# Rotary attention with per-tile residual sums and squares, a gate with tokens on partitions, and another engine order for the sorted experts, in a two-layer decoder on one Trainium2 core

## The chip, the cores and the metric

The program runs on one core of one Trainium2 chip. The metric is device time in microseconds (us) of one launch, the median of several runs. Engines: TensorE (PE, matmuls; PEld is its weight load), VectorE (DVE), ScalarE (ACT), GpSimd (POOL), SyncE (SP, which here only starts DMAs). Each engine runs its own instruction list in order; they meet at semaphores.

## The reference

The input is 16 tiles of 128 tokens with 256 features, float32. Six stages follow each other, each of the form x = layernorm(x + stage(x)). The change touches the third, the rotary attention of layer 0 and the experts that follow it:

```
h = rms(x, ln_w)                              # x * rsqrt(mean(x*x) + 1e-5) * w
q, k, v = h @ wq, h @ wk, h @ wv              # 32 heads, 8 key heads, 64 each, rotary
x = x + softmax(causal(q k^T / 8)) v @ wo     # this x is X1 below
h = rms(x, ff_ln_w)
logits = h @ wg                               # 16 experts
topv, topi = top_k(logits, 4); gate = softmax(topv)
y = (silu(h w1[e]) * (h w3[e])) @ w2[e]       # for the 4 experts e of each token
x = x + sum(gate * y)
```

## The kernel before

X is the residual stream in on-chip memory (16 tiles of 128 x 256), X1 a second array of that shape. Each stage is a block: inside, the engines run freely, and a block ends when all of them have reached its end.

**Rotary attention** (`rope_attention`, with `diff` false) runs 64 steps, four head groups g for each tile i. `groups` unrolls two tiles, loops over i = 2 to 15, and then drains the pipeline with T = 16, the lag being five steps. In every engine `step(i, g, on)` lists its work of one step. ACT ends step g = 0 with `square_x` (L1099, the sum of squares of a tile of X for the first norm), VectorE multiplies it out in `mean_square` (L1163) and GpSimd takes the root by a power of -1/2 (`rstd_x`, L1372). `residual` (L1211, step g = 0) writes X1 of tile i - 2 as attention output plus X. TensorE runs the mask matmuls (L926), scores (L933), transposes (L961), the value product (L949) and the projections (L147).

**Gate** (`turn_and_gate`) is a block of its own with J = 4 groups of four tiles. ACT squares the 16 tiles of X1 (L1488), VectorE makes the means (L1542) and adds X1 to X (L1544), GpSimd takes the roots (L1530), VectorE scales into a two-buffer `xs` (L1550), TensorE transposes (L1564), ACT copies to hT (L1495), and TensorE multiplies with the 16 gate columns as the stationary operand and 512 tokens moving (L1572), so that the logits lie with experts on partitions. ACT copies them (L1501), TensorE transposes them back in 16 pieces (L1585), ACT copies them out (L1515). Between the roots GpSimd multiplies the rows with the norm weights (`rows`, L1524); SP stores each group (L1773) and then starts the six loads of the next attention (L140, L3256). `moe_route` (from L1663) follows.

**Sorted experts** (`moe_sparse`) walks over 47 slot tiles of 256 tokens, one expert each. `walk` writes out the first and last three bodies; the loop holds four. Body s does the following, each engine in its written order:
- TensorE: transposes of tile s+1 (L1839), up products of s (24 matmuls, L1852), down products of s-1 (12 matmuls, L1865).
- ACT: high part of the hidden values of s-1 (`a_hi`, L1879), high part of x of s+1 (`x_hi`, L1885), scaled output of s-2 (`y`, L1893, two instructions), high part of the down weights of s (`down_hi`, L1901), of the up weights of s+1 (`up_hi`, L1908), silu of s (L1914).
- VectorE: `a_lo` (L1924), routing gates (L1932, L1938), `x_lo` (L1942), `down_lo` (L1947), `up_lo` (L1953), product of silu and up (`prod`, L1958). Each lo subtracts the hi from the full value.
- GpSimd: starts the gathers, two for rows (L1814) and one for an expert's weights (L1756, into one of four buffers). The weights of expert e wait for `down_lo` of e-4.

Of the kernel before, what the change touches and what calls it, by code (L numbers as in the profile page):

```python
# [19 lines left out]
P = 128  # L20
# [819 lines left out]
def rope_attention(chip, L, prefetch):  # L840
# [63 lines left out]
    with nc.Block() as block:  # L904
# [137 lines left out]
        def _(act):  # L1042
# [68 lines left out]
            def step(i, g, on):  # L1111
# [14 lines left out]
                else:  # L1126
# [31 lines left out]
        def _(dve):  # L1158
            def mean_square(i):
                dve.wait_ge(*x_sq(i + 1))  # L1160
                if not isinstance(i, int) or i:
                    dve.wait_ge(*x_rs(i))
                nc.vector.tensor_scalar(B.xms[:, 0:1], B.xss[:, 0:1], 1.0 / D, LN_EPS, ALU.mult,  # L1163
                                        ALU.add).then_inc(x_ms.sem, 1)

# [135 lines left out]
            def step(i, g, on):  # L1301
# [27 lines left out]
                else:  # L1329
# [22 lines left out]
            if not diff:  # L1352
                mean_square(0)
                scale_x(0)
# [14 lines left out]
        def _(pool):  # L1369
# [32 lines left out]

            def step(i, g, on):
# [13 lines left out]
                if on(0):  # L1417
# [38 lines left out]
    else:  # L1456
        made.update({x_sq: T + 1, x_ms: T + 1, x_rs: T + 1})
# [4 lines left out]
def turn_and_gate(chip, src, hT, wg, E, out, loaded, n_loads, rms_vec=None, sync=None):  # L1462
# [3 lines left out]
    nc, B, X = chip.nc, chip.bufs, chip.X  # L1466
    staged, turned, copied, sq, ms, rs = chip.turn
    lT_ready, lT_proj, l_turned = chip.gate
    rms = rms_vec is not None
    lT = chip.lT  # L1470
    J = T // 4
    logits_bank = chip.banks[6]
    xs = B.work[:, :].rearrange("p (b t d) -> p b t d", b=2, t=4)

    with nc.Block() as block:

        if sync is not None:
            @block.sync
            def _(sp):
                sync(sp)  # L1480

        @block.scalar
        def _(act):
            def square(j):
                for t in range(4 * j, 4 * j + 4):
                    if t:
                        act.wait_ge(*sq(t))
                    nc.scalar.activation(B.junk[:, 0:D], src[:, t, :], ACT.Square,  # L1488
                                         accum_out=B.ssall[:, t:t + 1]).then_inc(sq.sem, 1)

            def copy(j):
                act.wait_ge(*turned(j + 1))
                for k in range(KT):
                    scale = chip.vecs[:, rms_vec + k:rms_vec + k + 1] if rms else 1.0
                    a = nc.scalar.activation(hT[:, k, j * GW:(j + 1) * GW], chip.banks[2 * (j % 2) + k][:, :],  # L1495
                                             ACT.Copy, scale=scale)
                a.then_inc(copied.sem, 1)

            def copy_logits(j):
                act.wait_ge(*lT_proj(j + 1))  # L1500
                nc.scalar.activation(lT[0:E, j * GW:(j + 1) * GW], chip.banks[4 + j % 2][0:E, :],  # L1501
                                     ACT.Copy).then_inc(lT_ready.sem, 1)

            if rms:
                square(0)
                square(1)
            for j in range(J):
                copy(j)
                if rms and j + 2 < J:
                    square(j + 2)  # L1510
                if j > 0:
                    copy_logits(j - 1)
            copy_logits(J - 1)
            act.wait_ge(*l_turned(1))
# [3 lines left out]
        @block.gpsimd  # L1518
        def _(pool):
            if rms:  # L1520
                def rows(j):
                    pool.wait_ge(*staged(j + 1))
                    pool.wait_ge(*chip.summed(j + 1))
                    nc.gpsimd.tensor_tensor(src[:, 4 * j:4 * j + 4, :], xs[:, j % 2, :, :],  # L1524
                                            chip.ln_row[:, :].unsqueeze(1).broadcast_to([P, 4, D]),
                                            ALU.mult).then_inc(chip.rows_made.sem, 1)

                for j in range(J):
                    pool.wait_ge(*ms(j + 1))
                    nc.gpsimd.tensor_tensor(B.rall[:, 4 * j:4 * j + 4], B.vall[:, 4 * j:4 * j + 4],  # L1530
                                            chip.mhalf[:, 0:4], ALU.pow).then_inc(rs.sem, 1)
                    if j > 0:
                        rows(j - 1)
                rows(J - 1)

        if rms:
            @block.vector
            def _(dve):
                for j in range(J):
                    ts = slice(4 * j, 4 * j + 4)  # L1540
                    dve.wait_ge(*sq(4 * j + 4))
                    nc.vector.tensor_scalar(B.vall[:, ts], B.ssall[:, ts], 1.0 / D, LN_EPS,  # L1542
                                            ALU.mult, ALU.add).then_inc(ms.sem, 1)
                    nc.vector.tensor_tensor(X[:, ts, :], X[:, ts, :], src[:, ts, :], ALU.add).then_inc(chip.summed.sem, 1)  # L1544
                    dve.wait_ge(*rs(j + 1))
                    if j >= 2:
                        dve.wait_ge(*turned(j - 1))
                        dve.wait_ge(*chip.rows_made(j - 1))
                    for t in range(4):
# [1821 lines left out]
```

## Time and profile before

| | |
|---|---|
| median of 3 runs | 2508.27 us (2503.47 to 2511.82) |
| the profiled execution | 2510.77 us |
| its span in the trace | 2509.0 us |
| PE, DVE, ACT, POOL busy, share of the span | 89, 75, 67, 35% |

A timeline line reads: start in us, length in us, engine, line of the kernel, operation, output <- inputs, shapes, how many; in brackets the idle time of the engine before it, and who ended that. Consecutive instructions on an engine overlap a little in the trace, so a cadence is taken from start to start. A windows line reads: stretch, its length, then for PE, PEld, DVE, ACT and POOL the busy time and (in parentheses) the instructions, then the granted TensorE clock as a share of full speed, the busy share of the DMA engines, and GB/s. Steady parts of the three stages are 640 to 1160 us (attention), 1171 to 1200 us (gate), and 1257 to 1494 us (experts).

### The profile page before, as it was taken

The page shows a single profiled execution, that of the slowest core. Times are in us where ns is not written, and L with a number is a line of the kernel's source. Part 1 is how long each engine was busy: PE and PEld are TensorE (multiplying, and loading weights), DVE is VectorE, ACT ScalarE, POOL GpSimd, SP SyncE. Part 2 cuts the span into 40 slices and gives each one's busy share as a digit, 9 for nine tenths or more (in the row PEclk, how much of TensorE's full clock was granted, in tenths as well). Part 3 has the DMA queues.
Part 4 walks back from the last instruction along what each step waited for, and adds up shares of the span by engine and source line. Part 5 has one row for each costly group of instructions (what it writes and reads, how often), then busy time and mean ns, then how long its engine had stood idle before and what let it go on. Part 6 is the DMA issues. An engine that isn't in the chain of part 4 may idle for free. (4 is left out here: it accounts for less than half of the span.)

```text
span 2509.0 us, 52053 instructions
## 1 busy us (share of the span) xinstructions
PE 2220.6 (89%) x16110; PEld 1884.4 (75%) x16110; DVE 1880.5 (75%) x4861; ACT 1683.1 (67%) x5927; POOL 874.2 (35%) x1044
## 2 busy tenths in 40 slices
PE   2359999997799999997499985999999989999987
PEld 1238898996677777775299983888888779999965
DVE  5947888886777777776777776899999847777743
ACT  4558898986566666665167765888888846666631
POOL 1334565552322222223255534555554201111100
PEclk9569999998899999999599997999999989999988
DMA  6140000000000000000477763111111010000001
GB/s 230 39 129 12 15 15 16 15 10 2 1 1 0 0 0 0 0 0 18 159 252 250 248 187 95 18 19 19 19 18 16 1 45 8 6 6 6 4 1 34
DMA packets 62701, 119.83 MB, mean 48 GB/s; under 512 B 9692, under 2 KB 49896, under 8 KB 60456
## 3 DMA queue, kind: packets, MB, share of 16 engines
q0 software_dynamic: 24912, 63.84, 9.9%
q1 hardware_dynamic: 37720, 55.17, 6.2%
q8 instruction: 32, 0.52, 0.1%
q14 instruction: 37, 0.30, 0.0%
HBM read 100.70 MB, written 18.28 MB: 47 GB/s over the span
## 5 line engine op out<-in xcount | busy, mean ns | idle before, releaser
L1076 ACT ACTIVATE p<-bank,nm 128x128 f32<-128x128 f32 x896 | 319.6, 387 | 72.6 <-DVE nm L1262 72.6
L1419 POOL TENSOR_TENSOR work<-work 128x512 f32<-128x512 f32 x128 | 162.4, 1269 | 521.2 <-DVE work L1242 521.2
L147 PE MATMUL bank<-weights_b_r,qko_r 128*128 128x256 f32 x1792 | 289.1, 290 | 0.0
L147 PEld LDWEIGHTS bank<-weights_b_r,qko_r 128*128 128x128 f32 x1792 | 242.8, 192 | 15.7 <-issue 15.3
L147 PE MATMUL bank<-weights_a_r,qko_r 128*128 128x256 f32 x1280 | 235.7, 307 | 1.4 <-DVE qko_r L1256 1.4
L147 PE MATMUL bank<-weights_a_r,xT_hi 128*128 128x512 f32 (+1 forms) x512 | 204.6, 400 | 10.5 <-DVE xT_lo L1177 4.0
L1262 DVE TENSOR_REDUCE nm<-bank 128x4 f32<-128x512 f32 x256 | 164.9, 686 | 61.2 <-PE bank L933 61.2
L1076 ACT ACTIVATION_READ_ACCUMULATOR p<-bank,nm 128x1 f32 x896 | 203.8, 228 | 0.0
L147 PEld LDWEIGHTS bank<-weights_a_r,qko_r 128*128 128x128 f32 x1280 | 180.3, 191 | 17.1 <-issue 15.1
L147 PE MATMUL bank<-weights_b_r,xT_hi 128*128 128x256 f32 (+1 forms) x640 | 191.8, 337 | 0.7 <-ACT qko L1065 0.7
L933 PEld LDWEIGHTS bank<-qko 64*128 64x128 f32 x2048 | 124.3, 187 | 52.7 <-issue 51.9
L1852 PE MATMUL bank<-weights_a_r,qko_r 128*128 128x256 f32 x1128 | 149.4, 290 | 11.9 <-DVE qko_r L1953 11.9
L1852 PEld LDWEIGHTS bank<-weights_a_r,qko_r 128*128 128x128 f32 x1128 | 139.8, 194 | 22.9 <-DVE qko_r L1953 16.9
L1056 ACT ACTIVATE qko_r<-bank 128x512 fp32r<-128x512 f32 x128 | 76.6, 598 | 115.9 <-PE bank L949 58.7
L933 PE MATMUL bank<-qko 64*128 64x128 f32 x2048 | 148.8, 285 | 0.5 <-ACT qko L1066 0.5
L147 PE MATMUL bank<-weights_a_r,xT_lo 128*128 128x512 f32 (+1 forms) x384 | 140.5, 366 | 0.0
L492 ACT ACTIVATE p<-bank,nm 128x128 f32<-128x128 f32 x256 | 90.5, 365 | 73.2 <-DVE nm L604 73.2
L147 PEld LDWEIGHTS bank<-weights_b_r,xT_hi 128*128 128x128 f32 x640 | 116.8, 195 | 21.9 <-issue 11.1
L405 PE MATMUL bank<-work,weights_a 128*128 128x128 f32 x1024 | 129.5, 281 | 1.2 <-ACT qko L516 0.7
L147 PE MATMUL bank<-pT_r,ctx_r 128*128 128x512 f32 x384 | 121.2, 424 | 4.3 <-DVE pT_r L587 4.3
L405 PEld LDWEIGHTS bank<-work,weights_a 128*128 128x128 f32 x1024 | 123.0, 196 | 1.8 <-ACT qko L516 1.0
L792 POOL TENSOR_TENSOR rqs<-stat_e,mhalf 128x4 f32<-128x4 f32 x64 | 65.2, 1018 | 163.6 <-DVE stat_e L629 163.6
(496 smaller groups left out, 6602.0 us busy)
## 6 DMA issues: line engine op xcount, KB each, us to landing
moe_out<-work SPq DMA_DIRECT2D x47, 256.0 KB, 2.7
weights_b<-l0a_wg_in SPq DMA_DIRECT2D x1, 2304.0 KB, 10.6
X<-x_in SPq DMA_DIRECT2D x1, 2048.0 KB, 17.9
weights_a<-l0x_wq_in SPq DMA_DIRECT2D x1, 2048.0 KB, 12.4
weights_a<-l0x_wo_in SPq DMA_DIRECT2D x2, 1024.0 KB, 19.2
weights_b<-l0f_wq_in SPq DMA_DIRECT2D x1, 2048.0 KB, 7.9
weights_a<-l0f_wo_in SPq DMA_DIRECT2D x1, 2048.0 KB, 14.0
moe_rows<-X SPq DMA_DIRECT2D x4, 512.0 KB, 3.0
```

The costliest lines, as they stand in the source:

```text
L147: mm = nc.tensor.matmul(out, x, y, start=(first and n == 0), stop=(last and n == len(ops) - 1), **kw)
L405: mm = nc.tensor.matmul(PQ[:, b * P:(b + 1) * P], W["wq"].whole[:, t, c], B.xT32[:, t * P:(t + 1) * P], start=(t == 0), stop=(t == KT - 1))
L492: e = nc.scalar.activation(B.p[:, h % 2, 0, b * P:(b + 1) * P], PS[:, b * P:(b + 1) * P], ACT.Exp, bias=B.nm[:, b:b + 1], scale=sc, accum_ ...
L792: nc.gpsimd.tensor_tensor(B.rqs[:, (g - 1) % 2, :], B.stat_e[:, 4:8], chip.mhalf[:, 0:4], ALU.pow).then_inc(q_rs.sem, 1)
L933: mm = nc.tensor.matmul(PSs[a][:, b * P:(b + 1) * P], B.qT[lo:hi, h % 2, b * P:(b + 1) * P], B.kT[lo:hi, h % 2, k * P:(k + 1) * P], start= ...
L1056: nc.scalar.activation(B.oT[0][:, (g - j) % 2, :], PO[:, :], ACT.Copy).then_inc(oT_high.sem, 1)
L1076: e = nc.scalar.activation(p_buf(h, a)[:, b, :], PSs[a][:, b * P:(b + 1) * P], ACT.Exp, bias=B.nm[:, j:j + 1], accum_out=B.sums[:, h, j:j ...
L1262: nc.vector.tensor_reduce(B.nm[:, 4 * a:4 * a + 4], PSs[a][:, :].rearrange("p (b k) -> p b k", b=4), AX.X, ALU.max, negate=True).then_inc( ...
L1419: nc.gpsimd.tensor_tensor(B.qr[:, :], B.t1[:, :], B.t2[:, :], ALU.add).then_inc(q_roped.sem, 1)
L1852: mm = nc.tensor.matmul(banks[2 + 2 * b + m][:, h * 256:(h + 1) * 256], w[:, b, m, k, h * P:(h + 1) * P], x[:, b, k, :], start=(n == 0), s ...
```

## The change

The attention takes over, tile by tile, the squares, the means, the residual sum and the roots for the second norm. The gate block loses them, gets four `xs` buffers (two in `work`, two in `p`), lets GpSimd's `rows` wait until all tiles are scaled, and multiplies with the tokens as the stationary operand, so that the logits come out with tokens on partitions. In the experts ACT and VectorE do the same operations in another order.

```diff
@@ rope_attention, ACT
+            def square_y(i):
+                act.wait_ge(*y_read(i))
+                act.wait_ge(*ln_var(i - 1))
+                nc.scalar.activation(B.res[:, :], X1[:, i - 2, :], ACT.Square, accum_out=B.dev2[:, 0:1]).then_inc(ln_sq.sem, 1)
...
                     if on(0) and g == 0:
                         square_x(i + 1)
+                    if (on(6) and g == 1) or (isinstance(i, int) and i == T + 1):
+                        square_y(i)
@@ VectorE
+            def mean_square_y(i):
+                dve.wait_ge(*ln_sq(i - 1))
+                nc.vector.tensor_scalar(...vall of tile i - 2..., B.dev2[:, 0:1], 1.0 / D, LN_EPS, ALU.mult, ALU.add).then_inc(ln_var.sem, 1)
...
+                    if (on(7) and g == 2) or (isinstance(i, int) and i == T + 1):
+                        mean_square_y(i)
@@ GpSimd
+            def add_y(i):
+                pool.wait_ge(*y_read(i))
+                nc.gpsimd.tensor_tensor(X[:, i - 2, :], X[:, i - 2, :], X1[:, i - 2, :], ALU.add).then_inc(chip.summed.sem, 1)
+                pool.wait_ge(*ln_var(i))
+                at = slice(i - 2, i - 1) if isinstance(i, int) else bass.ds(i - 2, 1)
+                nc.gpsimd.tensor_tensor(B.rall[:, at], B.vall[:, at], chip.mhalf[:, 0:1], ALU.pow).then_inc(ln_rstd.sem, 1)
...
+                if not diff and ((on(8) and g == 3) or (isinstance(i, int) and i == T + 1)):
+                    add_y(i)
@@ turn_and_gate: squares, copy_logits, the roots, the means, the sums and the 16 back transposes go
+            pool.wait_ge(*staged(J))
+            for j in range(J):
+                nc.gpsimd.tensor_tensor(src[:, 4 * j:4 * j + 4, :], xs[j], ...ln_row..., ALU.mult).then_inc(chip.rows_made.sem, 1)
...
-                for k in range(KT):
-                    mm = nc.tensor.matmul(chip.banks[4 + j % 2][0:E, :], wg[:, k, :], hT[:, k, j * GW:(j + 1) * GW],
-                                          start=(k == 0), stop=(k == KT - 1))
+                for t in range(4 * j, 4 * j + 4):
+                    for k in range(KT):
+                        mm = nc.tensor.matmul(logits_bank[:, t * E:(t + 1) * E], hT[:, k, t * P:(t + 1) * P], wg[:, k, :],
+                                              start=(k == 0), stop=(k == KT - 1), skip_group_check=True)
```

The order of a body of the experts (the instructions and their waits are unchanged):

```
ACT before:     a_hi, x_hi, y, down_hi, up_hi, silu
ACT after:      x_hi, a_hi, up_hi, y, silu, down_hi
VectorE before: a_lo, gates, x_lo, down_lo, up_lo, prod
VectorE after:  gates, x_lo, a_lo, up_lo, prod, down_lo
```

## Rows read from the trace of the kernel before

**Rows 1.** Busy time by stretch: attention, then experts.
```profile
640.00:1160.00 520.00, 507.64 (x4025) 401.05 (x4021) 382.12 (x834) 336.60 (x1402) 141.53 (x203) 0.99 0.00 0
...
1257.00:1494.00 237.00, 225.93 (x1805) 215.31 (x1803) 185.94 (x315) 170.82 (x314) 122.58 (x129) 1.00 0.75 244
```

**Rows 2.** Timeline of ACT, VectorE and GpSimd through one expert tile.
```profile
1352.47 0.67 DVE L1958 TENSOR_TENSOR work<-work,bank 128x512 f32<-128x512 f32 x1
...
1353.17 0.63 ACT L1879 ACTIVATE weights_a_r<-work 128x512 fp32r<-128x512 f32 x1 [1.45 <-DVE work L1958]
...
1355.42 1.06 ACT L1908 ACTIVATE qko_r<-weights_a 128x1024 fp32r<-128x1024 f32 x1
...
1356.52 1.27 DVE L1953 TENSOR_TENSOR qko_r<-weights_a,qko_r 128x1024 fp32r<-128x1024 f32 x1 [0.25 <-ACT qko_r L1908]
1356.53 0.94 POOL L1756 DMA_INDIRECT weights_a<-l0f_experts_in,weight_row  x1 [1.79 <-DVE v_r L1947]
```

**Rows 3.** Timeline of TensorE, start of that tile's successor.
```profile
1357.84 3.14 PE L1852 MATMUL bank<-weights_a_r,qko_r 128*128 128x256 f32 x24 [0.23 <-DVE qko_r L1953]
```

**Rows 4.** Timeline of TensorE, the second tile of the experts.
```profile
1257.38 0.60 PE L1839 MATMUL bank<-ident,X 128*128 128x128 f32 x4
...
1257.73 3.11 PE L1852 MATMUL bank<-weights_a_r,qko_r 128*128 128x256 f32 x24
...
1262.12 0.60 PE L1839 MATMUL bank<-ident,X 128*128 128x128 f32 x4
```

**Rows 5.** Timeline of TensorE, up products of the third and last tile.
```profile
1263.09 3.13 PE L1852 MATMUL bank<-weights_a_r,qko_r 128*128 128x256 f32 x24 [0.37 <-DVE qko_r L1953]
...
1494.52 3.14 PE L1852 MATMUL bank<-weights_a_r,qko_r 128*128 128x256 f32 x24 [0.62 <-DVE qko_r L1953]
```

**Rows 6.** Gathers of expert weights in the same stretch, issue to landing.
```profile
DMA to landing us min/median/max: 4.9/5.2/5.6
```

**Rows 7.** Gate: timeline of its ends and SP, and two lines' instructions (ns min/median/max).
```profile
1170.65 0.42 DVE L1211 TENSOR_TENSOR X<-bank,X 128x256 f32<-128x256 f32 x1 [1.79 <-PE bank L147]
1171.38 0.42 ACT L1488 ACTIVATE junk<-X 128x256 f32<-128x256 f32 x1 [3.24 <-PEq L904]
...
1175.75 1.14 DVE L1550 TENSOR_SCALAR work<-X,rall 128x256 f32<-128x256 f32 x4 [0.92 <-POOL rall L1530]
...
1195.88 0.51 SPq L140 DMA_DIRECT2D weights_b<-l1a_wq_in  x1
...
1200.26 1.32 DVE L1663 MAX8 top<-scores 128x8 f32<-128x16 f32 x16 [7.25 <-PEq L1475]
...
L1530 POOL TENSOR_TENSOR rall<-vall,mhalf x4: 1911/1915/1929, 1173.8 to 1187.8; 128x4 f32<-128x4 f32 x4
...
L1524 POOL TENSOR_TENSOR X<-work,ln_row x4: 2342/2346/2354, 1178.9 to 1193.1; 128x1024 f32<-128x1024 f32 x4
```

**Rows 8.** The page's group of L405: float32 weight loads of full width.
```profile
L405 PEld LDWEIGHTS bank<-work,weights_a 128*128 128x128 f32 x1024 | 123.0, 196 | 1.8 <-ACT qko L516 1.0
```

**Rows 9.** Busy time and granted clock by stretch, in the gate.
```profile
1182.20:1185.00 2.80, 2.72 (x9) 1.70 (x10) 1.85 (x4) 0.75 (x3) 2.48 (x2) 0.50 0.56 187
1185.00:1187.00 2.00, 1.58 (x4) 0.25 (x2) 2.00 (x2) 1.94 (x7) 1.75 (x1) 0.94 0.00 0
```

**Rows 10.** Attention: timeline of steps g = 2 and g = 3, and groups of lines.
```profile
1033.44 0.28 ACT L1052 ACTIVATE v<-bank 128x128 f32<-128x128 f32 x1 [1.23 <-DVE t2k L1250]
...
1043.91 1.22 DVE L1271 TENSOR_TENSOR p<-p,rs 128x1024 f32<-128x1024 f32 x1
...
1045.55 0.60 PE L961 MATMUL bank<-ident,p 128*128 128x128 f32 x4
...
L1372 POOL TENSOR_TENSOR xr<-xms,mhalf 128x1 f32<-128x1 f32 x13 | 7.1, 549 | 40.9 <-DVE xms L1163 40.9
...
L1099 ACT ACTIVATE junk<-X 128x256 f32 x13 | 6.1, 467 | 0.0
L1099 ACT ACTIVATION_READ_ACCUMULATOR junk<-X 128x1 f32 x13 | 3.2, 249 | 0.0
```

More of the change, by code:

```diff
@@ L1352, in _ @@
             if not diff:
+                nc.vector.memset(B.tick[:, 1:2], 0.0).then_inc(ln_var.sem, 1)
                 mean_square(0)
@@ L1456, in rope_attention, with turn_and_gate @@
     else:
-        made.update({x_sq: T + 1, x_ms: T + 1, x_rs: T + 1})
+        made.update({x_sq: T + 1, x_ms: T + 1, x_rs: T + 1, ln_sq: T, ln_var: T + 1, ln_rstd: T, chip.summed: T})
     for signal, k in made.items():
         signal.passed(k)
[L1462 to L1470, printed above, removed]
+def turn_and_gate(chip, src, hT, wg, E, out, loaded, n_loads, rms_vec, sync):
+    nc, B = chip.nc, chip.bufs
+    staged, turned, copied = chip.turn[0:3]
+    gated = chip.lT_proj
@@ L1504, in _ @@
[L1504 to L1514, printed above, removed]
+            act.wait_ge(*gated(J))
             nc.scalar.activation(out, logits_bank[:, 0:T * E].rearrange("p (t e) -> p t e", t=T),
@@ L1519, in _ @@
         def _(pool):
[L1520 to L1549, printed above, removed]
-                        m = nc.vector.tensor_scalar(xs[:, j % 2, t, :], src[:, 4 * j + t, :],
-                                                    B.rall[:, 4 * j + t:4 * j + t + 1], None, ALU.mult)
-                    m.then_inc(staged.sem, 1)
+            pool.wait_ge(*staged(J))
@@ new lines, in _ @@
+            for j in range(J):
+                nc.gpsimd.tensor_tensor(src[:, 4 * j:4 * j + 4, :], xs[j],
+                                        chip.ln_row[:, :].unsqueeze(1).broadcast_to([P, 4, D]),
+                                        ALU.mult).then_inc(chip.rows_made.sem, 1)
+        @block.vector
+        def _(dve):
+            for j in range(J):
+                for t in range(4):
+                    m = nc.vector.tensor_scalar(xs[j][:, t, :], src[:, 4 * j + t, :],
+                                                B.rall[:, 4 * j + t:4 * j + t + 1], None, ALU.mult)
+                m.then_inc(staged.sem, 1)
@@ L1582, in _ @@
                     turn(j + 2)
[L1583 to L1590 removed]
+    for s, k in ((turned, J), (copied, J), (gated, J), (chip.logits, 1), (staged, J), (chip.rows_made, J)):
         s.passed(k)
@@ L1873, in body @@
             def body(s, q, on):
+                if on(1):
+                    b = (q + 1) % 2
+                    act.wait_ge(*turned(s + 2))
+                    if on(-1):
+                        act.wait_ge(*up_done(s))
+                    nc.scalar.activation(flat(x_hi[:, b, :, :]), banks[0][:, :], ACT.Copy).then_inc(x_high.sem, 1)
                 if on(-1):
@@ L1880, in body @@
                 if on(1):
-                    b = (q + 1) % 2
-                    act.wait_ge(*turned(s + 2))
+                    nq = (q + 1) % 4
+                    b = nq % 2
+                    act.wait_ge(*chip.expert_in[nq]((s + 1 - nq) * 4 + 16))
                     if on(-1):
                         act.wait_ge(*up_done(s))
-                    nc.scalar.activation(flat(x_hi[:, b, :, :]), banks[0][:, :], ACT.Copy).then_inc(x_high.sem, 1)
+                    nc.scalar.activation(up_hi[:, b, :, :, :], raw[:, nq, 0:2, :, :], ACT.Copy).then_inc(up_high.sem, 1)
                 if on(-2):
@@ L1897, in body @@
                     b = q % 2
+                    act.wait_ge(*up_done(s + 1))
+                    if on(-2):
+                        act.wait_ge(*a_split(s - 1))
+                    nc.scalar.activation(flat(prod[:, b, :, :]), banks[2 + 2 * b][:, :], ACT.Silu).then_inc(silu_done.sem, 1)
+                if on(0):
+                    b = q % 2
                     act.wait_ge(*chip.expert_in[q]((s - q) * 4 + 16))
@@ L1943, in body @@
                                             ALU.subtract).then_inc(x_split.sem, 1)
-                if on(0):
-                    b = q % 2
-                    dve.wait_ge(*down_high(s + 1))
-                    nc.vector.tensor_tensor(down_lo[:, b, :, :], raw[:, q, 2, :, :], down_hi[:, b, :, :].bitcast(F32),
-                                            ALU.subtract).then_inc(down_split.sem, 1)
+                if on(-1):
+                    b = (q - 1) % 2
+                    dve.wait_ge(*a_high(s))
+                    nc.vector.tensor_tensor(flat(a_lo[:, b, :, :]), flat(prod[:, b, :, :]), flat(a_hi[:, b, :, :]).bitcast(F32),
+                                            ALU.subtract).then_inc(a_split.sem, 1)
                 if on(1):
```

68 lines of the change are left out of this document (18 added, 50 removed).

## The prediction, made before the changed kernel was run

> **What bounds the kernel now.** I read the page first (which stages keep TensorE below full), then busy time by stretch, then the timeline of one period in each of the three stages that the diff touches, and the waits there. In the attention TensorE is busy 507.64 of 520 us, while ACT and GpSimd are busy 336.60 and 141.53 us [rows 1]: it is bound by TensorE, and extra work of the other engines costs nothing as long as it lies in their gaps. In the experts TensorE shows 225.93 of 237 us [rows 1], which looks like the same bound. It isn't quite: it stalls once a tile, and VectorE's `up_lo` ends the stall [rows 3]. The gate is a chain across all engines with TensorE mostly idle, and the reader is to see there which queue arrives last.
>
> The experts' period of 5.24 us is a ring of ACT and VectorE, read off one tile [rows 2]. `prod` starts at 1352.47 and lasts 0.67; `a_hi` follows at 1353.17; then x_hi, y and down_hi stand in ACT's order before `up_hi`, which starts at 1355.42, 2.25 us after `a_hi`, and lasts 1.06; `up_lo` starts at 1356.52 and lasts 1.27, and the next `prod` is queued right behind it, 5.24 us after the last one. Nothing in this ring waits for TensorE. What TensorE needs when it doesn't wait is shown by the second tile, where everything was ready: its transposes start at 1257.38, the up products at 1257.73, and the next transposes, behind the down products, at 1262.12 [rows 4]. That is 4.74 us for the 40 matmuls of a tile.
>
> **The experts' new order.** No instruction is added. The ring that goes through both engines is now up_hi (1.06), up_lo (1.2), prod (0.7 with its hand-over) and a_hi (about 0.55, as 0.63 with overlap) [rows 2], some 3.5 us, since x_hi now stands ahead of a_hi, and y and down_hi behind up_hi. The other bounds per tile come from the stretch's 45 tiles: VectorE 185.94 / 45 = 4.13, ACT 3.80, GpSimd 2.85 busy over 43 gathers of weights, and the DMA engines 0.75 x 237 / 45 = 3.95 us [rows 1]. So TensorE at 4.74 is the slowest.
>
> Do the hand-overs fit? Set a body's transposes at 0, and take 0.6 to 0.7 us for each instruction of 512 columns, as in the two shown [rows 2]. Then x_hi starts at 0.6, x_lo at 1.25, and a_lo runs from 1.95 to 2.65, while the down products want it when the up products are through, at about 3.3 (0.35 + 3.11 [rows 4], less their overlap). up_lo ends at 4.1; the next up products want it at 4.74 + 0.35 = 5.1. silu waits for the up products, so prod runs from 4.15 to 4.8 and down_lo to 5.5, and the routing gates fill VectorE until x_lo of the next body at 6.0. The shortest slack is a_lo's 0.65 us, and VectorE is nearly full. down_lo now stands behind up_lo and prod, so GpSimd asks for expert weights later, at 5.8; they land 5.2 us after issue [rows 6], at 11.0, and `up_hi` wants them three bodies on, at 3 x 4.74 + 1.7 = 15.9: 4.9 us to spare. silu's wait stands ahead of down_hi alone, which the down products want a body later.
>
> From the third to the last up products there are 44 periods in 231.4 us [rows 5], 5.26 each; the 0.02 over 5.24 I take for the loop's edges and keep. New: 44 x 4.76 = 209.4, a gain of 22.0 us. The third tile itself stalled as well, 1263.09 [rows 5] against 1262.12 + 0.35: another 0.6. The first and last tiles keep their chains. Experts: **-22.6 us**. Bounds: if only the stall that the timeline marks goes, 0.23 a tile [rows 3], it is -10; without any edge it is -23.5.
>
> **The gate.** Before, the last `residual` ends at 1171.07, and the block's first instruction starts 0.31 later [rows 7]. Now behind that residual come square_y (0.47 + 0.25 less overlap [rows 10]), mean_square_y (an instruction of one column, 0.2 with its hand-over) and the root, 0.55 [rows 10]; GpSimd's sum, which reads no more than a quarter of the 1024 columns of `rows` (2.346 [rows 7], so about 0.6), lies beside the first two. I add 1.4 us: the block starts at 1172.75. Inside, VectorE scales 16 tiles without a break. Four took 1.14 us with GpSimd quiet [rows 7], so all take 4.5, to 1177.25. GpSimd's four `rows` follow back to back, 4 x 2.346 = 9.4, to 1186.65. Before, the last of them started at 1193.1 and ended at 1195.44; SP's store and six load issues hang on it, the first load going out at 1195.88, and the next block began at 1200.26 [rows 7], 4.8 us after it. New: 1191.45, or **-8.8 us**.
>
> The logits must be there by then. TensorE can start when four tiles are scaled, 1174.0. Eight transposes take about 1.1 at full clock (four take 0.60 [rows 4]). The 32 new products run as 64 passes, as each float32 product in this trace runs as two, each bound by a weight load of 128 x 128: 123.0 / 1024 = 0.12 us [rows 8], so 1.9 us a group. The granted clock there was 0.50 (1.2 GHz) in a stretch that began after an idle one, and 0.94 in the next, 3 us on [rows 9]. With the first two turns at half clock (2 x 2) the products start at 1178.0; the first group takes up to 2.7, three more groups with two turns between them 8.0: 1188.7, the logits out at 1189.1, and the next block could start at 1189.4. SP's 1191.45 covers that by 2 us. Were the clock at half throughout, 4 x 3.85 + 2 x 2 from 1178.0 gives 1197.4, a start at 1198.1 and a gain of only 2.2 us.
>
> At this block a rule can be weighed. A root of one column takes GpSimd 0.55 us in the attention [rows 10], one of four columns 1.92 in the gate [rows 7], where it starts beside VectorE's sum of two arrays. The Trainium skill (SBUF — State Buffer, Who interferes with whom) says that a VectorE instruction with two SBUF inputs contends with a GpSimd instruction that reads SBUF, and that whichever issues second fully blocks. By that rule, the trace agrees. The old gate paid for it and the new one doesn't, which the rows above already hold; but it speaks against the new GpSimd work in the attention (rival 3).
>
> **The attention.** square_y adds 0.72 us to ACT 14 times in the loop, at the end of step g = 1, where ACT idles 1.23 us before its next instruction [rows 10]; behind it that copy and the next exponentials are queued. It waits for a residual of the step before. mean_square_y adds less than 0.2 to VectorE. GpSimd's sum and root, 1.2 us a tile, go to an engine that is 27% busy [rows 1]. I cost all of it at nothing, with ACT's gap as the cover. Without that cover it would be 14 x 0.72 = +10 us.
>
> **Sum.** -22.6 - 8.8 + 0 = -31.4 against the profiled execution's own 2510.77 (span 2509.0), which gives 2479.4. The median of the runs is 2.5 us lower; from 2508.27 it is 2476.9. I say 2477.
>
> **Rivals.**
> 1. *Another ring in the experts.* VectorE is nearly full in the new order, and the 4.74 rests on one tile. If the period stops at 5.0, the experts give 44 x 0.26 = -11: 2488. For it: 4.13 us of VectorE work and waits between its instructions. Against: no slack found is under 0.6 us.
> 2. *The gate ends with TensorE.* The clock stays at 1.2 GHz for long, or the weight loads cost more than 0.12: the gate gives 2 to 6 instead of 8.8, 2480 to 2484. For it: 0.50 at the start [rows 9]. Against: the new block gives TensorE denser work, and 0.94 followed 3 us after work resumed.
> 3. *Two engines at one port in the attention.* GpSimd's sum and root at g = 3 fall near VectorE's division of p at 1043.91, an instruction with two inputs in on-chip memory. If the root goes first, VectorE is up to 0.55 us late; p is ready at 1045.13 and TensorE turns it at 1045.55 [rows 10], a slack of 0.42. So 14 x 0.13 = +2 us, 2479; with no slack at all +8. The skill's rule named above would do this; the mechanism is seen in the gate's roots, and only the order of the two is open.
> 4. *The order does nothing*, because the transfers or GpSimd's queue hold the old pace: only the gate's gain is left, 2499. Against: 4.9 us of slack and a DMA share of 0.75.
> 5. *Slower.* The experts' three subtractions have two inputs in on-chip memory, and GpSimd issues three gathers of 0.94 us a tile. If each subtraction were held for one issue, VectorE would need 4.13 + 2.8 = 6.9 us a tile, 44 x 1.7 = +75 over before: 2574 with the gate's gain. It decides from 5.26 + 8.8 / 44 = 5.46 us a tile, 1.3 us more on VectorE. Against: `up_lo` starts beside such an issue today and takes 1.27 us, less than twice the 0.67 of prod with half its columns [rows 2].
>
> **How the numbers follow.** Chances: forecast (2471 to 2483) 0.60; rival 1 0.15; rival 2 0.10; rival 3 0.05; rival 4 0.07; rival 5 0.03. The range leaves out 4 and 5, takes in 1 with some excess, and reaches down to the fullest gains (-23.5, -9.5) with the 4 us by which runs differ: 2470 to 2493. A measurement of this kernel can tell about 0.3% (7.5 us) from no change. Rival 4 lies close to that bound and gives half of its chance to no change: faster 0.93, same 0.04, slower 0.03.
>
> **What would show it.** In the profile after: up products every 4.74 to 4.80 us, with no wait for VectorE; x_hi waiting for the transposes, silu for the up products; the attention as long as before, its p transposes unmoved. The gate's first instruction 1.7 us after the last residual, 16 scalings in about 4.5 us, `rows` back to back, SP's last issue after the logits, and routing 18.7 us after the block's start. Wrong would be: TensorE waiting for a_lo or down_lo, a granted clock of 0.50 past 1181 in the gate, an attention over 2 us longer, or GpSimd's gathers landing too late for up_hi.

## The result, and the profile after

| | before | after |
|---|---|---|
| median of the runs | 2509.44 us (2503.47 to 2511.82, 4 runs) | 2478.6 us (2474.34 to 2479.31, 4 runs) |
| the profiled execution and its span | 2510.77, 2509.0 us | 2479.19, 2477.4 us |

The ratio is 0.9877 (95% interval 0.9856 to 0.9898). The changed kernel was run once more with the last experiments: 2473.63 us (2472.32 to 2477.28, 4 runs), ratio 0.9869 (0.9854 to 0.9884). The second execution's profile is called "after again" below.

Where the time went, from the first and last instructions of four stages, in us. "Up to the attention" ends where its mask matmuls (L926) begin; "attention" ends with the last residual; "gate" goes from there to the routing's first instruction; "routing" to the first up product; "experts" from the start of the first up product to that of the last. Most of the starts are read to 0.1 us, so a stage can be off by 0.1.

| profile | up to the attention | attention | gate | routing | experts | rest | span |
|---|---|---|---|---|---|---|---|
| before | 638.2 | 532.9 | 29.2 | 52.1 | 245.0 | 1011.6 | 2509.0 |
| after | 638.8 | 534.9 | 24.1 | 52.1 | 221.7 | 1005.8 | 2477.4 |
| after again | 636.0 | 533.8 | 23.2 | 52.1 | 221.7 | 1004.0 | 2470.8 |
| forecast for after | 638.2 | 532.9 | 20.4 | 52.1 | 222.4 | 1011.6 | 2477.6 |

(The forecast's gate runs from the residual's end at 1171.07 to 1191.45; its experts are before's 245.0 less 22.6.)

Busy time by stretch of after, attention and experts (stretch, length, then PE, PEld, DVE, ACT, POOL busy, granted clock, DMA share, GB/s), as in [rows 1]:

```profile
640.00:1160.00 520.00, 504.57 (x3970) 401.68 (x4030) 383.82 (x848) 341.91 (x1427) 159.62 (x233) 0.99 0.00 0
1257.00:1470.00 213.00, 212.67 (x1792) 212.50 (x1792) 184.66 (x315) 175.23 (x315) 161.30 (x127) 1.00 0.88 267
```

In the experts TensorE is now busy without a gap, 212.67 of 213 us, against 225.93 of 237. The timeline of TensorE in after, one tile, shows the period and no bracket with a wait, where [rows 3] had one in every tile:

```profile
1302.76 0.60 PE L1810 MATMUL bank<-ident,X 128*128 128x128 f32 x4
1303.11 3.11 PE L1823 MATMUL bank<-weights_a_r,qko_r 128*128 128x256 f32 x24
1306.06 1.61 PE L1836 MATMUL bank<-v_r,weights_a_r 128*128 128x256 f32 x12
1307.50 0.60 PE L1810 MATMUL bank<-ident,X 128*128 128x128 f32 x4
```

From 1302.76 to 1307.50 are 4.74 us, as between the transposes of [rows 4]. ACT, VectorE and GpSimd of the same tile in after:

```profile
1303.39 0.60 ACT L1850 ACTIVATE weights_a_r<-bank 128x512 fp32r<-128x512 f32 x1 [0.76 <-PE bank L1810]
1303.89 0.62 ACT L1856 ACTIVATE weights_a_r<-work 128x512 fp32r<-128x512 f32 x1
1304.41 1.05 ACT L1863 ACTIVATE qko_r<-weights_a 128x1024 fp32r<-128x1024 f32 x1
...
1304.63 0.68 DVE L1913 TENSOR_TENSOR weights_a_r<-work,weights_a_r 128x512 fp32r<-128x512 f32 x1
1305.49 1.23 DVE L1919 TENSOR_TENSOR qko_r<-weights_a,qko_r 128x1024 fp32r<-128x1024 f32 x1 [0.18 <-ACT qko_r L1863]
...
1305.81 1.73 POOL L1785 DMA_INDIRECT X<-moe_rows,token_row  x1 [0.30 <-issue]
```

ACT now waits for TensorE once a tile (`x_hi`, L1850, 0.76 us), and the chain x_hi, a_hi, up_hi, up_lo runs from 1303.39 to 1306.72. The next up products start at 1307.86: up_lo is 1.1 us early. a_lo (L1913) ends at 1305.31, 0.75 us before the down products at 1306.06 want it.

The gate of after, from the last residual to the routing's first instruction, as in [rows 7]:

```profile
1173.30 0.42 DVE L1223 TENSOR_TENSOR X<-bank,X 128x256 f32<-128x256 f32 x1 [1.78 <-PE bank L147]
1173.76 0.42 ACT L1104 ACTIVATE res<-X 128x256 f32<-128x256 f32 x1 [2.96 <-DVE X L1223]
...
1174.54 0.55 POOL L1423 TENSOR_TENSOR rall<-vall,mhalf 128x1 f32<-128x1 f32 x1
...
1175.45 2.19 DVE L1529 TENSOR_SCALAR work<-X,rall 128x256 f32<-128x256 f32 x8 [0.99 <-PEq L904]
...
1197.79 1.32 DVE L1634 MAX8 top<-scores 128x8 f32<-128x16 f32 x16 [18.05 <-PEq L1499]
...
1184.43 4.67 POOL L1521 TENSOR_TENSOR X<-p,ln_row 128x1024 f32<-128x1024 f32 x2
...
1192.79 0.47 SPq L3227 DMA_DIRECT2D l1a_mask<-l1a_mask_in  x1
...
1197.10 0.38 ACT L1514 ACTIVATE scores<-bank 128x256 f32<-128x256 f32 x1 [5.37 <-PE bank L1549]
```

SP is through at 1193.26; ACT copies the logits at 1197.10 and the next block begins 0.31 us after that copy. TensorE ends this gate, not SP. TensorE in the same gate, and then its busy time and granted clock:

```profile
1176.64 3.67 PE L1541 MATMUL bank<-ident,work 128*128 128x128 f32 x16 [3.38 <-DVE work L1529]
1180.11 3.51 PE L1549 MATMUL bank<-wg0f,weights_a 128*128 128x16 f32 x16
...
1190.21 6.85 PE L1549 MATMUL bank<-wg0f,weights_a 128*128 128x16 f32 x32
```

```profile
1176.60:1180.30 3.70, 3.66 (x18) 3.55 (x18) 3.14 (x12) 1.27 (x2) 0.48 (x1) 0.50 0.00 0
...
1190.20:1197.10 6.90, 6.86 (x34) 6.75 (x32) 0.00 (x0) 1.27 (x3) 0.00 (x0) 0.50 1.03 371
```

It works without a gap for 20 us, and the granted clock is 0.50 (1.2 GHz) throughout.

### The profile page after: what moved, and what is told of

The parts are those of the page before. It is cut to its first block and busy times, and to the rows that moved or that the text cites. A ratio compares the mean times of both kernels' runs of the same rounds, so it can differ in the third digit from the quotient of the medians.

```text
span 2477.4 us, 52118 instructions
## 1 busy us (share of the span) xinstructions
PE 2205.0 (89%) x16018; PEld 1894.2 (76%) x16142; DVE 1869.3 (75%) x4870; ACT 1686.4 (68%) x5923; POOL 925.7 (37%) x1072
## 5 line engine op out<-in xcount | busy, mean ns | idle before, releaser
L147 PEld LDWEIGHTS bank<-weights_b_r,qko_r 128*128 128x128 f32 x1792 | 242.8, 192 | 15.5 <-issue 15.2
L1785 POOL DMA_INDIRECT X<-moe_rows,token_row x94 | 130.5, 1388 | 54.7 <-issue 28.3
L405 PE MATMUL bank<-work,weights_a 128*128 128x128 f32 x1024 | 128.4, 279 | 1.2 <-ACT qko L516 0.7
## 6 DMA issues: line engine op xcount, KB each, us to landing
X<-x_in SPq DMA_DIRECT2D x1, 2048.0 KB, 18.1
```

Of the source, the lines that this page charges most:

```text
L147: mm = nc.tensor.matmul(out, x, y, start=(first and n == 0), stop=(last and n == len(ops) - 1), **kw)
L405: mm = nc.tensor.matmul(PQ[:, b * P:(b + 1) * P], W["wq"].whole[:, t, c], B.xT32[:, t * P:(t + 1) * P], start=(t == 0), stop=(t == KT - 1))
L1785: nc.gpsimd.indirect_dma_start(rows[:, j % 4, h, :], None, dram["moe_rows"], bass.IndirectOffsetOnAxis(ap=B.token_row[:, 2 * j + h:2 * j + ...
```

## The experiments

All are edits of the changed kernel unless it is said otherwise. Each profile's stages, in us, measured as in the table above:

| profile | up to the attention | attention | gate | experts | rest | span |
|---|---|---|---|---|---|---|
| both old orders | 634.7 | 533.7 | 23.2 | 244.7 | 1006.7 | 2495.1 |
| ACT's new order alone | 636.6 | 532.7 | 23.4 | 290.5 | 1007.8 | 2543.1 |
| VectorE's new order alone | 637.7 | 534.6 | 23.3 | 242.5 | 1006.4 | 2496.7 |
| old product | 639.0 | 535.0 | 20.0 | 222.1 | 1006.0 | 2474.2 |
| old product, again | 639.6 | 535.1 | 20.1 | 221.9 | 1004.3 | 2473.1 |
| new product and fillers | 637.0 | 532.8 | 22.9 | 221.6 | 1005.5 | 2471.9 |
| rows early | 637.5 | 534.4 | 25.4 | 225.1 | 1008.0 | 2482.5 |
| rows on VectorE, old product | 638.6 | 533.0 | 18.4 | 222.5 | 1007.0 | 2472.1 |
| the same, TensorE kept busy | 638.9 | 534.9 | 17.3 | 222.3 | 1009.6 | 2475.6 |
| no new work in the attention | 637.1 | 533.7 | 18.6 | 222.0 | 1007.9 | 2471.8 |
| three squares in the attention | 635.4 | 533.8 | 24.3 | 222.5 | 1009.0 | 2477.1 |

**The order of the experts.** Both old orders back, everything else as changed:

```diff
-ACT: x_hi, a_hi, up_hi, y, silu, down_hi        -VectorE: gates, x_lo, a_lo, up_lo, prod, down_lo
+ACT: a_hi, x_hi, y, down_hi, up_hi, silu        +VectorE: a_lo, gates, x_lo, down_lo, up_lo, prod
```

> The changed kernel with ACT and VectorE of the experts back in their old order; attention and gate as changed. Theory (the ring of ACT and VectorE set the old pace): up products every 5.24 us again, 44 x 0.50 = +22 us against the changed kernel, about 2501. Rival (part of the gain of 31 us came from where TensorE's clock happened to fall, and not from the order): less than +15.

Measured: 2494.95 us (2494.46 to 2496.89), ratio to before 0.9948 (0.9932 to 0.9965). Its experts took 244.7 us, as before's 245.0, against 221.7: the order is worth 23.0 us, all in that stage. The span grew by only 17.7, since the stages ahead of the experts came 6.2 us shorter in this profile, 4.1 of them ahead of the attention, where the edit changes nothing. Then one engine's order alone, first ACT's (VectorE's is the old one), then VectorE's (ACT's is the old one):

> ACT of the experts in the new order, VectorE in the old one (down_lo ahead of up_lo and prod). Theory: down_lo now waits for down_hi, which stands behind silu, which waits for the up products, and up_lo of the next tile is queued behind down_lo; the ring is up products 3.1, silu 0.6, down_hi 0.6, down_lo 0.7, up_lo 1.2, about 6.2 us a tile: 44 x 1.5 = +65 us against the changed kernel, slower than the kernel before. Rival (ACT's order alone makes the gain): 4.74 us a tile, no change.

> VectorE of the experts in the new order, ACT in the old one (a_hi first, then x_hi, y, down_hi, up_hi, silu). Theory: the ring a_hi to up_hi (2.25), up_hi (1.1), up_lo (1.2), prod (0.7) is whole, so 5.24 us a tile, +22 us against the changed kernel. Rival (VectorE's order makes the gain): 4.74 us a tile, no change.

Measured: 2544.87 and 2498.51 us, one run each. The up products' line, ACT's new order alone (what ended TensorE's idle time, us, times):

```profile
L1823 PE MATMUL bank<-weights_a_r,qko_r x1128: 277/283/582, 1244.8 to 1535.3; 128*128 128x256 f32 x188
  DVE qko_r L1924: 110.2, 83
```

and the same wait with VectorE's new order alone (first to last up products 1247.8 to 1490.3):

```profile
  DVE qko_r L1919: 8.4, 36
```

Half of the change makes things much worse: the stage takes 290.5 us, (290.5 - 221.7) / 44 = 1.56 us a tile more than after, where 1.5 was expected. VectorE's old order puts down_lo ahead of up_lo, and ACT's new one makes down_hi last, behind silu, which waits for the tile's up products; so up_lo stands behind the whole of ACT's list, and the next up products behind up_lo. The other half gains only 2.5 us of 245.0, and is 20.8 behind after (22 were expected). The gain is a property of the two lists together, which is what a ring through both engines means.

**The gate's product.** The gate columns stationary again, 512 tokens moving, with the copies and the 16 back transposes that belong to it:

```diff
-for t in range(4 * j, 4 * j + 4):
-    for k in range(KT):
-        mm = nc.tensor.matmul(logits_bank[:, t * E:(t + 1) * E], hT[:, k, t * P:(t + 1) * P], wg[:, k, :], ...)
+for k in range(KT):
+    mm = nc.tensor.matmul(chip.banks[4 + j % 2][0:E, :], wg[:, k, :], hT[:, k, j * GW:(j + 1) * GW], ...)
```

> The changed kernel with the gate's products as before: the 16 gate columns stationary, 512 tokens moving, copies and 16 back transposes; everything else as changed. In the changed kernel TensorE ends the gate 3.5 us after SP, at a granted clock of 0.50 from 1176 us on although it is busy without a break. Theory (products with 16 moving columns don't bring the clock up): here the clock goes to full inside the gate, as before the change, and the stretch from the last residual to routing's first instruction falls from 24.1 to about 21.5 us. Rival (the clock stays at half because of what came before the block): clock 0.50 throughout, 24 us or more.

> The changed kernel with the gate columns stationary again (the same kernel as in the run of that edit alone before), beside the next one on the same chip: 20 us for the gate against 24 with the new product, so 0.9984 of its time, some 4 us less. Rival: the difference seen before was the phase of the clock elsewhere, and the two agree within 1 us.

Measured: 2473.93 us (2472.12 to 2476.01), ratio to before 0.9863 (0.9846 to 0.9879), and in the last group of runs, on another chip, 2470.98 us (2470.46 to 2474.9), 0.9853 (0.9838 to 0.9868), beside 2473.63 of after again. The gate takes 20.0 and 20.1 us instead of 24.1 and 23.2. The medians differ by 4.7 and 2.6 us in the same direction; the intervals of the ratios overlap, so that this rests on the stage, not on the total. TensorE in the first of them, and its clock:

```profile
1180.50 2.94 PE L1559 MATMUL bank<-weights_a,wg0f 128*16 128x512 f32 x4
1183.38 1.09 PE L1550 MATMUL bank<-ident,p 128*128 128x128 f32 x8
```

```profile
1175.60:1182.40 6.80, 5.50 (x19) 3.71 (x20) 4.29 (x16) 2.54 (x4) 2.33 (x2) 0.52 0.00 0
1182.40:1189.00 6.60, 6.60 (x27) 2.44 (x26) 0.00 (x0) 3.71 (x6) 6.60 (x4) 0.98 0.62 211
```

The clock rises during the first products of 512 moving columns, and eight transposes take 1.09 us instead of 1.95. To see that the clock and not the weight loads made the new product slow, two throw-away matmuls of 512 columns were put ahead of each group of it:

```diff
+for _ in range(2):
+    nc.tensor.matmul(chip.banks[7][:, 0:2 * D], chip.ident[:, :], xs[0][:, 0:2, :], start=True, stop=True)
 pe.wait_ge(*copied(j + 1))
```

> The changed kernel (tokens stationary, 16 moving columns), with two extra float32 matmuls of 512 moving columns into an unused bank ahead of each of the four product groups in the gate. Theory (it is the kind of matmul that leaves the clock at half, not the history): the granted clock goes to full inside the gate, some 3 to 6 us after the first extra ones, and the products' 64 passes then take half as long; the stretch from residual to routing is 22 to 25 us in spite of 16 added passes (2.4 us a group at half clock). Rival (the 16-column products keep the clock down whatever stands between): clock 0.50 throughout, 24.1 + 4 x 2.4 = about 33 us.

Measured: 2473.66 us (one run), gate 22.9 us. TensorE in it, first group, and then its busy time and granted clock over all four:

```profile
1175.57 2.50 PE L1547 MATMUL bank<-work,ident 128*128 128x512 f32 x4
1177.92 1.85 PE L1551 MATMUL bank<-wg0f,weights_a 128*128 128x16 f32 x16
```

```profile
1176.90:1191.90 15.00, 15.00 (x95) 11.43 (x93) 0.00 (x0) 2.71 (x5) 8.28 (x4) 1.00 0.71 241
```

A group of 16 passes takes 1.85 us at the full clock against 3.43 to 3.51 at half, and a group of the old product took 1.89 at full clock (1184.40 in the old product's profile). So it is the clock that makes the new product slow here. The forecast's 1.9 us for a group was right for a clock that the products themselves never got. The fillers' own time (2.50 and three times some 1.9 us) eats most of what they give.

**GpSimd's rows.** They wait for their own four tiles again, not for all sixteen:

```diff
-pool.wait_ge(*staged(J))
 for j in range(J):
+    pool.wait_ge(*staged(j + 1))
```

> The changed kernel, but GpSimd starts each group's rows as soon as that group is scaled, beside VectorE's scaling of the next groups. Theory (the two engines hold each other at a shared port): VectorE's 16 scalings take 4.3 us in the changed kernel and about 4.3 + 3 x 2.0 = 10 us here, with single scalings of over 2 us; TensorE's third and fourth turns come later only if they are reached by that, so the stretch changes by 0 to +2 us. Rival (no such hold): scalings 4.3 us, the stretch ends no later, SP 3 us earlier.

Measured: 2484.29 us (one run), gate 25.4 us. VectorE and GpSimd in it:

```profile
1173.61 4.29 DVE L1529 TENSOR_SCALAR work<-X,rall 128x256 f32<-128x256 f32 x8 [0.99 <-PEq L904]
1177.83 6.38 DVE L1529 TENSOR_SCALAR p<-X,rall 128x256 f32<-128x256 f32 x8
...
1177.98 2.40 POOL L1521 TENSOR_TENSOR X<-work,ln_row 128x1024 f32<-128x1024 f32 x1 [0.75 <-DVE work L1529]
```

The 16 scalings take 10.6 us instead of 4.3 (1175.45 to 1179.74 in after), because VectorE stands still while an instruction of `rows` (2.40 us) runs: single scalings take up to 2.45 us, against 0.34 otherwise. That is the Trainium skill's rule for the port that VectorE and GpSimd share (SBUF — State Buffer, Who interferes with whom): the one that issues second stands still until the first is through. By that rule, the trace agrees, and the added wait for all of `staged` is what avoids it. SP's first load starts 15.2 us after the residual's end, hardly earlier than the 15.8 in after (1189.53 - 1173.72), and TensorE, at half clock and fed later, ends the block. This kernel's experts took 225.1 us, 3.4 more than after. Of those, 2.7 are two late down products near the stage's end, whose waits the profile names only "issue". They come from a late store: ACT's scaled output `y` waits three times, 5.6 us in all, for a store of an earlier y to land (12.0 us at the most, 5.8 in the median), and silu, prod, a_hi and a_lo, which the down products want, follow it:

```profile
1465.95 0.84 ACT L1871 ACTIVATE work<-bank,slot_gate 128x256 f32<-128x256 f32 x2 [2.74 <-DMA moe_out<-work]
```

Why the store was late isn't shown.

Then `rows` on VectorE, right behind its scalings, with the old product; and the same with TensorE kept busy by throw-away bfloat16 matmuls:

```diff
+for j in range(J):      # VectorE, behind the scalings; GpSimd's four go
+    dve.wait_ge(*staged(j + 1))
+    nc.vector.tensor_tensor(src[:, 4 * j:4 * j + 4, :], xs[j], ...ln_row..., ALU.mult).then_inc(chip.rows_made.sem, 1)
+for _ in range(8):      # second kernel only: TensorE, behind the attention's groups
+    nc.tensor.matmul(PS[:, :], ident_b[:, :], mask[:, :], start=True, stop=True)
+for _ in range(5):      # second kernel only: TensorE, ahead of turn(0)
+    nc.tensor.matmul(chip.banks[7][:, :], chip.ident_b[:, :], chip.tables["l0f"][2][:, :], start=True, stop=True)
```

> The changed kernel with the gate columns stationary again and the rows multiplied by VectorE right behind its scalings (four instructions of about 1.2 us) instead of by GpSimd; no throw-away matmuls. SP is then through at about 1189 instead of 1193.3, and the logits come last. Theory (with the old product the logits and SP arrive nearly together, so that taking SP's part away gains little): the gate takes 19 to 20 us, the time is that of the old product within 1 us. Rival (SP's last issue alone was the end there): 16 to 17 us, 3 to 4 less.

> The changed kernel with the gate columns stationary again (one matmul of 512 tokens per group, as before), with the rows multiplied by VectorE right behind its scalings instead of by GpSimd, and with TensorE kept occupied by throw-away bfloat16 matmuls of 512 columns: eight at the end of the attention, five at the start of the gate. With the old product alone the gate took 20.0 us from the last residual's end to the routing's first instruction, and the granted clock was 0.50 for most of it up to 1182.4. If the clock is what is left of TensorE's chain, the gate takes 17 to 18 us, some 2 to 3 us less, and the time is about 2471. Rival: the throw-away matmuls delay the end of the attention's block, or the clock falls all the same: 20 us or more, 2474 or above.

Measured: 2470.57 us (2468.89 to 2477.35), 0.9856 (0.9840 to 0.9872), gate 18.4 us, between what the two theories expected; and 2476.79 us (2472.26 to 2477.79), 0.9871 (0.9856 to 0.9887), gate 17.3 us. The ends of the first, with SP through at 1187.16:

```profile
1186.71 0.45 SPq L3239 DMA_DIRECT2D l1a_mask<-l1a_mask_in  x1
...
1189.37 0.38 ACT L1523 ACTIVATE scores<-bank 128x256 f32<-128x256 f32 x1 [1.25 <-PE bank L1569]
```

With the old product SP was through 19.5 us after the residual's end and ACT's copy of the logits 19.1. Here it is 15.5 and 18.1: the copy decides, and of the 1.6 us that the gate is shorter, only 0.4 came from SP's part; 1.0 came from a quicker TensorE chain (its first 16 transposes took 3.02 us instead of 3.68, the clock being full for part of them), 0.2 from the hand-over at the block's end. In the second kernel the granted clock was 1.00 from 1170 on:

```profile
1175.00:1180.00 5.00, 4.16 (x24) 2.35 (x24) 4.51 (x17) 2.19 (x4) 0.12 (x1) 1.00 0.00 0
```

The gate came out as expected (17 to 18 us), the total did not (2471 expected). Its gate is 2.8 us shorter than that of the old product again, its rest 5.3 us longer, in instructions that are the same. The 5.3 us arise in places where the granted clock of the two profiles differs, as is shown for before and after below.

**The attention's new work.** Without square_y, mean_square_y and add_y (so the second norm of that layer gets no squares, roots or sums: this part of the computation is left out), and with three squares instead of one:

```diff
-square_y(i)      # ACT, g == 1; VectorE's mean_square_y and GpSimd's add_y likewise
```

```diff
+nc.scalar.activation(B.ctx4[:, 0:D], X1[:, i - 2, :], ACT.Square, accum_out=B.new_sum[:, 0:1])
+nc.scalar.activation(B.ctx4[:, D:2 * D], X1[:, i - 2, :], ACT.Square, accum_out=B.new_dev2[:, 0:1])
 nc.scalar.activation(B.res[:, :], X1[:, i - 2, :], ACT.Square, accum_out=B.dev2[:, 0:1]).then_inc(ln_sq.sem, 1)
```

> The changed kernel without the attention's new work: no squares, means, residual sums and roots for the second norm; nothing computes them, so X lacks X1 and the gate scales with stale values. Theory (the work lies in gaps): the last mask matmul comes as long after the first as in the changed kernel, within 0.5 us; only the start of the gate after the last residual is earlier, 0.3 instead of 1.75 us. Rival (it costs ACT's or the shared port's time): the attention is 2 to 10 us shorter. Routing may take another course with the stale values, so only attention and gate are read.

> The changed kernel with the squares of each tile done three times on ACT at the same place (two copies into spare space), 1.3 us more a tile. Theory (ACT's gap of 1.23 us is the cover, 0.5 of it is left): ACT is late by up to 0.8 us once a tile; TensorE's own slack behind it is not known from the rows, so the attention is 0 to 14 x 0.8 = 11 us longer; anything over 3 us shows the cover's edge. Rival (ACT has much more room than the gap): no change in the attention.

Measured: 2473.61 and 2478.84 us, one run each. Of the 128 groups of transposes of p (L961) in this attention, from the 11th to the 122nd: 448.97 us before, 449.47 after, 448.98 without the work, 449.00 with three squares. After again took 449.04. So the 0.5 us of after are scatter and not the new work, which costs 0.1 at most, and twice 0.7 us more on ACT cost nothing either, though the forecast gave the cover as one gap of 1.23 us. Without the work the gate's first instruction starts 0.33 us after the residual's end, against 1.73 us in after: the 1.4 us of the chain behind it are real. That kernel's gate is 18.6 us, 5.4 less than after's. The other 4.0 lie in the clock, which in its gate was full at first:

```profile
1171.00:1178.00 7.00, 5.29 (x45) 4.89 (x46) 4.29 (x16) 2.68 (x5) 2.51 (x2) 1.00 0.00 1
1178.00:1189.00 11.00, 10.49 (x53) 10.38 (x52) 0.00 (x0) 2.65 (x5) 6.77 (x3) 0.52 0.76 243
```

The clock fell here while TensorE worked through the new products. Its first group took 1.93 us, its last two 6.85:

```profile
1174.85 1.93 PE L1542 MATMUL bank<-wg0f,weights_a 128*128 128x16 f32 x16 [0.40 <-ACT weights_a L1503]
...
1181.64 6.85 PE L1542 MATMUL bank<-wg0f,weights_a 128*128 128x16 f32 x32
```

When the clock falls differs among the profiles, from 1.8 us behind the last residual (after) to 7.7 (this one). In all eight with the new product and no fillers it then stayed at 0.50 to the gate's end.

## Why the prediction was right, and where not

The forecast was 2477 and 2478.6 was measured, a gain of 31.6 us in the span against 31.4. The sum is near by luck in part: the gate gave 3.7 us less than forecast and the time up to the last residual grew by 2.6, while the experts gave 0.7 more and the rest, which no step held, 5.8.

**The experts: right in mechanism and size.** Period 4.74 instead of 4.76, the stage 23.3 us shorter (forecast 22.6). Nothing stalls for VectorE, and x_hi waits for the transposes. silu starts 0.04 us after the up products end (1303.11 + 3.11, against 1306.26), as forecast, but y ends only just ahead of it, so that no wait is marked. The half-changes show that the ring was read rightly: each engine's list alone gives +45.5 and -2.5 us. GpSimd's weight gathers wait for down_lo only once; they are held by its own queue. They take a median of 6.7 us to land instead of 5.2, which comes out of the 4.9 us to spare, with the DMA engines busier (0.88).

**The gate: wrong.** Forecast -8.8, measured -5.1 (29.19 to 24.07). All but one of its steps held: the block began 1.73 us after the residual (1.7), the scalings took 4.3 us (4.5), `rows` 9.3 (9.4), and SP was through at a time that gives the forecast's end: the old product, where SP does set it, has a gate of 20.0 us against the forecast's 20.4. The step that failed is "SP's 1191.45 covers that by 2 us": it took TensorE's products at the full clock after the first three microseconds. They ran at 0.50 to the end, 3.5 us a group instead of 1.9, and the block ended with TensorE, 4 us behind SP. That is rival 2's mechanism, priced at 2 to 6 us of gain, with a chance of 0.10. My bound for a clock at half throughout, a gate of 27.0 us (1171.07 to 1198.1), was too high by 3.0: a group takes 3.3 to 3.4 us from start to start instead of 3.85, two turns 1.75 instead of 2 each, and the products begin 4.7 us after the block instead of 5.3. The end of the old gate was read less than fully, too. I hung it on SP; in before the copy of the logits ended last, by 0.3 us (ACT, then SP):

```profile
1199.57 0.38 ACT L1515 ACTIVATE scores<-bank 128x256 f32<-128x256 f32 x1 [1.25 <-PE bank L1585]
```

```profile
1199.19 0.46 SPq L3256 DMA_DIRECT2D l1a_mask<-l1a_mask_in  x1
```

So both chains had to get shorter, and the forecast's gain stood on both. The reason that I gave against the rival (denser work) misread [rows 9]. The clock of before rose in its first products, which had the form that the change takes away (TensorE before):

```profile
1184.17 2.41 PE L1572 MATMUL bank<-weights_a,wg0f 128*16 128x512 f32 x4
```

The Trainium skill (TensorE: Matmul & The Clock Gate, The HAM clock gate) has the clock follow how busy TensorE has lately been. This trace doesn't bear that out for the new product: the engine worked for 20 us without a gap at 0.50. The measurement decides.

**The attention's new work: cost nothing, as forecast,** with more room than I gave it. Rival 3 (GpSimd's root beside VectorE's division of p) didn't occur. I had placed add_y a step early. It runs beside VectorE's step g = 0 and is through before the division (GpSimd, then VectorE, in after):

```profile
1052.11 0.74 POOL L1420 TENSOR_TENSOR X<-X  x1
1052.81 0.55 POOL L1423 TENSOR_TENSOR rall<-vall,mhalf 128x1 f32 x1
```

```profile
1053.67 1.22 DVE L1283 TENSOR_TENSOR p<-p,rs 128x1024 f32<-128x1024 f32 x1
```

**What no step held: other stages.** Up to the last residual after is 2.65 us later, beyond the experts the rest is 5.8 us shorter, in work that the change doesn't touch. Of the 2.65, 0.6 arise in the program's first 70 us and 0.5 in the attention's loop. The other 1.5 are the tail of the attention, at half clock from 1161.9 to 1165.3. TensorE in after, with the same lines at 1.67 and 1.08 us a step later:

```profile
1161.50 2.56 PE L147 MATMUL bank<-weights_a_r,qko_r 128*128 128x256 f32 x12
1164.00 1.72 PE L949 MATMUL bank<-pT,v 128*64 128x256 f32 x8
...
1167.47 1.67 PE L147 MATMUL bank<-weights_a_r,qko_r 128*128 128x256 f32 x12
```

That is 0.9 + 0.6 = 1.5 us, which the tail in before doesn't have. The same dip is in both profiles of the old product and in that with TensorE kept busy, and in no other; these four have the longest attentions (534.9 to 535.1 us, the others 532.7 to 534.6). An attention over 2 us longer was named as a sign of being wrong, and it is 2.06 longer; the new work isn't the reason, as after again, with the same work, took 533.8.

The 5.8 us arise in four places, found by setting VectorE's instructions of both profiles side by side: 1.3 at the start of the next attention, 2.8 at its end and in the gate behind it, and 3.0 less 1.4 in two places of the last 50 us. In each the granted clock of the two differs, and elsewhere they keep step within some tenths. Before, then after, from and to the same two instructions of the third place:

```profile
2464.38:2474.42 10.04, 10.04 (x35) 7.64 (x33) 0.68 (x3) 0.60 (x1) 1.01 (x1) 0.79 0.01 2
```

```profile
2434.57:2441.58 7.01, 7.01 (x31) 5.38 (x29) 0.69 (x2) 0.60 (x1) 1.02 (x1) 1.00 0.00 0
```

Over the fourteen profiles of the two tables the rest spans 1004.0 to 1011.6 us, the part up to the attention 634.7 to 639.6. Two profiles of the changed kernel alone differ by 1.8 and 2.8 us there. So some 5 us of one profile's total say nothing of an edit. Why the clock falls at other moments from one execution to the next, no run here shows.

**The rivals by number.** 1 (another ring, 5.0): not seen. 2: occurred in the gate. 3: not seen. 4 and 5: ruled out by the experts' 4.74; but a slower kernel was close by, since half of the same change costs 45 us.

The best kernels run are the old product with the new everything else, 2470.98, and that with `rows` on VectorE, 2470.57 (0.9853 and 0.9856 of before); between these two no difference can be told.

## What to carry to other kernels

Where two in-order engines feed each other, trace one round through both lists before counting busy shares, and change both lists together: one alone may cost more than both give. When a matmul is turned so that fewer columns move per weight load, price it at the clock that its own neighbours in the trace got, not at the clock that another form reached in the same place. Judge an edit worth a few microseconds by its stage in the trace, for the total carries the clock's scatter from elsewhere.

## What was not expected of the hardware

- float32 products with 16 moving columns, and transposes, kept TensorE busy for 20 us and left the granted clock at 0.50; in the kernel without the new work it fell from 1.00 among such products. With 512 moving columns in their place, or two such matmuls ahead of each group, it went to 0.98 and 1.00. Thirteen bfloat16 matmuls of 512 columns (1.90 and 1.24 us) in front kept it at 1.00 from 1170 to 1190.
- GpSimd's issues of row gathers got slower when the experts' period shrank: those of L1785 in the experts of after (ns, min/median/max).

```profile
L1785 POOL DMA_INDIRECT X<-moe_rows,token_row x84: 946/1170/1968, 1258.4 to 1455.1; - x84
```

  Before, the median was 946 ns over 86 of them. One of the two per tile takes 1.73 us, the other 1.1, with no wait shown; the weights' gathers stay at 0.94. GpSimd's busy share rose from 0.52 to 0.76 by this, so the next shortening of the period meets GpSimd at 1.73 + 1.1 + 0.94 + three gaps of 0.3 = 4.7 us, just the period it has. Whether GpSimd would then follow (its instructions may lengthen only because there is room) wasn't tried.
- The store of y lands 5.6 us after its issue instead of 2.8, with 267 GB/s on the DMA engines against 244. Nothing waited for it in after, but ACT's y did in eight of the ten profiles with both new orders, 0.5 to 5.6 us in all; only with the 5.6 did the experts get longer by more than 1 us. The stores are thus near to being felt as well.
